# Two feed-forward layers around a gated recurrence: loads from one queue, first statistics ahead of the biases, new orders

**Profile.** How to read it: one execution, slowest core, us unless ns; L and a number is a source line. 1 busy time by engine, 2 the same in 40 slices (tenths; PEclk the granted TensorE clock), 3 DMA queues, 4 the chain that set the end, 5 groups by cost and what they waited for, 6 DMA issues and landing times.

```text
span 249.5 us, 3983 instructions; the slowest of 8 cores (243.2 to 249.5 us)
## 1 busy us (share of the span) xinstructions
PE 224.6 (90%) x1368; PEld 145.5 (58%) x1368; DVE 189.9 (76%) x476; ACT 155.8 (62%) x259; POOL 100.1 (40%) x138
## 2 busy tenths in 40 slices
PE   4681998969899999999999999999999898897894
PEld 4560537649569844485444675446849586565851
DVE  3004277989899899287799899599897994998574
ACT  0222123759409596846979569987989869953620
POOL 1006100884389092971253972407514072162400
PEclk9998599999999999999999999999999999999799
DMA  4999970000000725007030370600126402040206
GB/s 52 235 291 321 341 272 6 0 0 3 1 3 1 161 39 140 0 3 166 2 84 7 81 168 1 147 24 0 31 56 126 128 3 85 3 168 0 87 0 252
DMA packets 11541, 21.75 MB, mean 87 GB/s; under 512 B 1153, under 2 KB 3201, under 8 KB 11266
## 3 DMA queue, kind: packets, MB, share of 16 engines
q1 hardware_dynamic: 10800, 20.98, 30.4%
q10 hardware_dynamic: 722, 0.53, 1.0%
HBM read 9.44 MB, written 4.19 MB: 55 GB/s over the span
## 4 chain that ended last, share of the span: by engine, by line
PE 54%; DVE 14%; ACT 12%; POOL 9%; DMA 5%; issue 3%; ACTq 1%; POOLq 0%; DVEq 0%
PE psum L1368 28%; PE psum L1374 14%; DMA columns_s<-in_columns 5%; PE psum L1350 4%; DVE state L936 4%; POOL norm L383 3%; ACT norm L549 3%; PE psum L1427 2%; PE psum L1465 2%; POOL rstd L360 2%; DVE stats L830 2%; POOL n3l L392 2%; PE psum L1473 2%; DVE resid L848 2%; DVE state L929 1%
## 5 line engine op out<-in xcount | busy, mean ns | idle before, releaser
L355 POOL TENSOR_SCALAR var_eps<-moments 128x4 f32<-128x4 f32 (+1 forms) x15 | 4.2, 283 | 76.1 <-DVE moments L835 75.9
L830 DVE BATCH_NORM_STATS2 stats<-resid 128x6 f32<-128x512 f32 x48 | 31.2, 678 | 0.1
L383 POOL TENSOR_SCALAR norm<-resid,neg_mean,rstd 128x512 f32<-128x512 f32 x32 | 29.8, 968 | 1.1 <-POOL n1l L392 0.2
L392 POOL TENSOR_TENSOR n2l<-cols,n2h 128x512 f16<-128x512 f32 (+1 forms) x20 | 19.4, 1001 | 19.7 <-ACT n2h L557 16.0
L1368 PE MATMUL psum<-n2h,wxl 128*128 128x512 f16 (+1 forms) x80 | 25.8, 336 | 0.0
L1368 PE MATMUL psum<-n2h,wxh 128*128 128x512 f16 (+1 forms) x80 | 25.8, 336 | 0.0
L1368 PE MATMUL psum<-n2h,wal 128*128 128x512 f16 (+1 forms) x80 | 25.4, 337 | 0.0
L1368 PE MATMUL psum<-n2h,wah 128*128 128x512 f16 (+1 forms) x80 | 25.4, 336 | 0.0
L531 ACT ACTIVATE gate<-psum,scales 128x512 f32<-128x512 f32 x16 | 10.9, 690 | 18.6 <-PE psum L1374 15.9
L392 POOL TENSOR_TENSOR n3l<-norm,n3h 128x512 f16<-128x512 f32 (+1 forms) x12 | 11.7, 1000 | 21.4 <-ACT n3h L557 21.4
L491 ACT ACTIVATE tanh_r<-psum,columns_s,scales 128x512 f32<-128x512 f32 (+1 forms) x20 | 13.6, 686 | 10.3 <-PE psum L1374 10.3
(11 more groups left out here) (148 smaller groups left out, 578.4 us busy)
## 6 DMA issues: line engine op xcount, KB each, us to landing
out_x<-resid SPq DMA_DIRECT2D x7, 512.0 KB, 2.8
resid<-in_x SPq DMA_DIRECT2D x3, 1024.0 KB, 18.5
cols<-squares_b SPq DMA_DIRECT2D x12, 256.0 KB, 4.6
norm<-squares SPq DMA_DIRECT2D x12, 256.0 KB, 4.6
norm<-in_w_q SPq DMA_DIRECT2D x4, 256.0 KB, 10.4
resid<-in_x SPq DMA_DIRECT2D x2, 512.0 KB, 14.1
norm<-in_w_out SPq DMA_DIRECT2D x2, 512.0 KB, 14.3
state<-in_w_x SPq DMA_DIRECT2D x1, 1024.0 KB, 22.6
```

Source lines behind the costliest of these rows:

```text
L383: nc.gpsimd.tensor_scalar(to, of, neg_mean[n][:, at:at + 1], rstd[n][:, at:at + 1], ALU.add, ALU.mult).then_inc(normed[n], 1)
L392: nc.gpsimd.tensor_tensor(split_view(nl[n][:, k, :], g), by_token(columns_of(n, g), g, k), split_view(nh[n][:, k, :], g), ALU.subtract).th ...
L830: nc.vector.bn_stats(stats[n][:, at, :], resid[:, at, :]).then_inc(stat[n], 1)
```

**Starting point.**

| | before |
|---|---|
| time, median of 3 runs (lowest to highest) | 250.9 us (250.22 to 253.05) |
| profiled execution: its time, its span on the slowest core | 251.33 us, 249.5 us |
| TensorE matmul busy, whole span | 224.6 us (90%) |
| VectorE, ScalarE, GpSimd busy | 189.9 us, 155.8 us, 100.1 us |
| TensorE busy from 0 to 40 us | 27.70 us |
| TensorE busy from 40 to 80 us | 36.61 us |
| TensorE busy from 80 to 120 us, from 120 to 160 us | 39.79 us, 40.00 us |
| TensorE busy from 160 to 200 us | 39.17 us |
| TensorE busy from 200 to 225 us, from 225 to 250 us | 22.72 us, 18.58 us |
| longest wait of TensorE: first transposes, for GpSimd's normalised rows | 5.6 us |

**Computes.**

```python
x = x + 0.5 * ffn(layernorm(x))      # soft tree of depth 8
x = x + recurrence(layernorm(x))
x = x + 0.5 * ffn(layernorm(x))      # the same weights again

# ffn: q = x Wq^T; gate = sigmoid(q routers^T)        (255 nodes)
#      leaf_prob = product of gate or 1 - gate along each path (256 leaves)
#      out = (leaf_prob leaf_values) Wout^T + Wout_b
# recurrence: r = sigmoid(x Wa^T + ba); i = sigmoid(x Wx^T + bx)
#      a_t = sigmoid(Lam) * exp(-r * log 8); b_t = sqrt(1 - a_t^2) * i * x
#      y_t = a_t * y_(t-1) + b_t
```

**Change tried.** The routers are loaded by one transfer instead of four, first in SyncE's queue; the four loads of Wq become two, with the first rows of `x` between them; ScalarE's queue keeps the columns and the output bias. The loads of the third and the last group of `x` behind the gate weights change places. VectorE takes the first statistics ahead of the work on the biases and the decay, and the scale of W1 ahead of the low parts of the first rows. The orders of all engines are written anew from there on (some hundred lines that move a call by a few places; their first lines are shown). No operation is added or taken away on a compute engine.

```diff
-    ORDER = [("logits1", 0, 0), ("warm", 0), ("warm", 1), ("leaves1", 0, 0), ("warm", 3), ("leaves1", 0, 1),
-             ("ffn1", 0, 0), ("ffn1", 0, 1), ("warm", 2), ("peaks", 0), ("rows1", 1, 0), ("rows1", 1, 1),
+    ORDER = [("logits1", 0, 0), ("warm", 0), ("warm", 2), ("leaves1", 0, 0), ("warm", 3), ("leaves1", 0, 1),
+             ("ffn1", 0, 0), ("ffn1", 0, 1), ("peaks", 0), ("warm", 1), ("rows1", 1, 0), ("rows1", 1, 1),
...
-            load_wq(0)
-            load_wq(1)
-            load(0)
-            load_wq(2)
-            load_wq(3)
-            load_leaves()
-            load_wout(0)
-            load_wout(1)
+            sp.dma_start(routers_t[:, :, 0:NODES], routers).then_inc(loaded_routers, 16)
+            for h in range(2):
+                sp.dma_start(wq_s[:, 2 * h:2 * h + 2, :], w_q[:, 2 * h:2 * h + 2, :]).then_inc(loaded_wq[h], 16)
+                if h == 0:
+                    sp.dma_start(resid[:, rows(0), :], x_t[:, rows(0), :]).then_inc(loaded_x[0], 16)
+            sp.dma_start(leaves_t[:, :, :], leaf_values).then_inc(loaded_leaves, 16)
+            for h in range(2):
                 sp.dma_start(wout_t[:, 2 * h:2 * h + 2, :], w_out[:, 2 * h:2 * h + 2, :]).then_inc(loaded_wout[h], 16)
...
             load_gates()
+            load(4)
             load(3)
-            load(4)
...
         def _(act):
-            for k in range(KD):
-                act.dma_start(routers_t[:, k, 0:NODES], routers[:, k, :]).then_inc(loaded_routers[k], 16)
             act.dma_start(columns_s[:, :, :], columns).then_inc(loaded_cols, 16)
...
             r_gate(0, 0)
-            i_gate(0, 0)
             r_gate(0, 1)
             leaves1_hi(1)
+            i_gate(0, 0)
+            gate_weights_hi(3)
...
+            row_stats(1, 0, 0)
+            row_stats(1, 0, 1)
             halve_biases()
             decay_bias()
-            row_stats(1, 0, 0)
-            row_stats(1, 0, 1)
             row_moments(1, 0)
             w1_peak()
+            w1_scale()
             first_rows_lo(0)
-            w1_scale()
             first_rows_lo(1)
             w1_lo()
-            combine_w2(0)
             for t in range(3):
                 row_stats(1, 1, t)
+            combine_w2(0)
             combine_w2(1)
...
             def w1_products():
+                pe.wait_ge(loaded_routers, 16)
                 pe.wait_ge(routers_padded, 1)
...
                 for k in range(KD):
-                    pe.wait_ge(loaded_routers[k], 16)
-                    pe.wait_ge(loaded_wq[k], 16)
+                    if k % 2 == 0:
+                        pe.wait_ge(loaded_wq[k // 2], 16)
```

More of the change, by code:

```diff
@@ L165, in macaron_kernel @@
         bias_row = cols2[1][0:1, KL * D:(KL + 1) * D]
-        loaded_leaves, loaded_bias, loaded_cols = map(sem, ("loaded_leaves", "loaded_bias", "loaded_columns"))
-        loaded_wq, loaded_routers = ([sem(f"loaded_{w}{k}") for k in range(KD)] for w in ("wq", "routers"))
-        loaded_wout = [sem(f"loaded_wout{k}") for k in range(2)]
+        loaded_routers, loaded_leaves, loaded_bias, loaded_cols = map(sem, (
+            "loaded_routers", "loaded_leaves", "loaded_bias", "loaded_columns"))
+        loaded_wq, loaded_wout = ([sem(f"loaded_{w}{k}") for k in range(2)] for w in ("wq", "wout"))
         loaded_wa, loaded_wx = sem("loaded_wa"), sem("loaded_wx")
@@ L423, in _ @@
             columns_lo(2, 1)
+            columns_lo(1, 3)
             row_scales(2, 2)
-            normalise_row(2, 2, 0)
-            columns_lo(1, 3)
+            for t in range(4):
+                normalise_row(2, 2, t)
             normalise_row(1, 4, 0)
[L428 to L431, removed]
             row_scales(3, 0)
             row_shift(3, 0)
+            normalise_row(1, 4, 1)
             columns_lo(2, 2)
@@ L643, in _ @@
             r_gate(0, 0)
-            i_gate(0, 0)
             r_gate(0, 1)
             leaves1_hi(1)
+            i_gate(0, 0)
+            gate_weights_hi(3)
             rows_hi(1, 2)
             r_decay(0, 0)
-            gate_weights_hi(3)
+            tanh_1(2, 0)
+            i_gate(0, 1)
+            r_decay(0, 1)
             r_gate(0, 2)
-            r_decay(0, 1)
-            i_gate(0, 1)
-            tanh_1(2, 0)
             r_square(0, 0)
             r_decay(0, 2)
+            tanh_1(2, 1)
@@ L656, in _ @@
             r_square(0, 1)
+            r_gate(0, 3)
+            i_gate(0, 2)
+            leaves1_hi(2)
             r_rest(0, 0)
-            tanh_1(2, 1)
-            r_gate(0, 3)
+            r_square(0, 2)
+            r_rest(0, 1)
+            r_rest(0, 2)
             r_decay(0, 3)
[L661 to L665, removed]
+            i_gate(0, 3)
             r_square(0, 3)
-            i_gate(0, 3)
+            r_rest(0, 3)
@@ L668, in _ @@
             columns_hi(2, 1)
-            r_rest(0, 3)
             roots(0)
+            i_gate(1, 0)
             r_gate(1, 0)
-            i_gate(1, 0)
-            r_decay(1, 0)
             r_gate(1, 1)
             columns_hi(1, 3)
-            r_square(1, 0)
-            r_decay(1, 1)
-            r_rest(1, 0)
[L679 to L684, removed]
+            r_decay(1, 0)
@@ L685, in _ @@
+            r_decay(1, 1)
+            r_gate(1, 2)
+            tanh_1(3, 0)
+            i_gate(1, 1)
+            r_square(1, 0)
+            r_decay(1, 2)
+            tanh_1(3, 1)
+            r_square(1, 1)
+            r_square(1, 2)
+            i_gate(1, 2)
+            r_rest(1, 0)
+            norm_row(3, 0, 0)
             r_gate(1, 3)
-            r_square(1, 2)
+            norm_row(3, 0, 1)
+            r_decay(1, 3)
+            leaves1_hi(3)
             r_rest(1, 1)
+            r_square(1, 3)
@@ L688, in _ @@
             r_rest(1, 2)
[L689 to L692, removed]
             r_rest(1, 3)
-            norm_row(3, 0, 0)
             i_gate(1, 3)
-            norm_row(3, 0, 1)
             columns_hi(2, 2)
             roots(1)
+            columns_hi(3, 0)
+            r_gate(2, 0)
+            r_gate(2, 1)
             i_gate(2, 0)
-            r_gate(2, 0)
             r_decay(2, 0)
-            columns_hi(3, 0)
-            r_gate(2, 1)
+            r_gate(2, 2)
@@ L704, in _ @@
+            r_decay(2, 1)
+            i_gate(2, 1)
             r_square(2, 0)
             r_rest(2, 0)
-            r_decay(2, 1)
+            r_square(2, 1)
             columns_hi(1, 4)
-            r_gate(2, 2)
-            i_gate(2, 1)
+            r_rest(2, 1)
+            tanh_3(0, 0)
             r_decay(2, 2)
-            tanh_3(0, 0)
-            r_square(2, 1)
             r_square(2, 2)
-            r_rest(2, 1)
             r_rest(2, 2)
+            i_gate(2, 2)
             tanh_1(4, 0)
-            for c in range(3):
+            for c in range(4):
@@ L718, in _ @@
                 norm_row(3, 1, c)
-            i_gate(2, 2)
             r_gate(2, 3)
-            norm_row(3, 1, 3)
             columns_hi(2, 3)
             r_decay(2, 3)
-            leaves3_hi(0)
             i_gate(2, 3)
@@ L728, in _ @@
             leaves1_hi(4)
+            leaves3_hi(0)
             roots(2)
             r_gate(3, 0)
+            r_gate(3, 1)
+            r_decay(3, 0)
+            r_square(3, 0)
             i_gate(3, 0)
-            r_decay(3, 0)
-            r_gate(3, 1)
+            columns_hi(3, 1)
+            r_decay(3, 1)
             i_gate(3, 1)
             r_gate(3, 2)
-            columns_hi(3, 1)
-            r_decay(3, 1)
+            r_square(3, 1)
+            r_rest(3, 0)
+            r_gate(3, 3)
             r_decay(3, 2)
-            r_square(3, 0)
-            r_gate(3, 3)
+            r_square(3, 2)
             r_decay(3, 3)
-            r_square(3, 1)
-            r_square(3, 2)
+            r_rest(3, 1)
+            r_rest(3, 2)
             tanh_3(1, 0)
-            for c in range(3):
-                r_rest(3, c)
             r_square(3, 3)
+            r_rest(3, 3)
             tanh_3(1, 1)
-            norm_row(3, 2, 0)
-            norm_row(3, 2, 1)
-            r_rest(3, 3)
+            for c in range(4):
+                norm_row(3, 2, c)
             i_gate(3, 2)
-            norm_row(3, 2, 2)
             i_gate(3, 3)
-            norm_row(3, 2, 3)
             columns_hi(2, 4)
-            leaves3_hi(1)
             roots(3)
-            i_gate(4, 0)
             r_gate(4, 0)
@@ L762, in _ @@
             r_square(4, 0)
+            i_gate(4, 0)
             r_gate(4, 1)
+            r_rest(4, 0)
+            r_decay(4, 1)
             r_gate(4, 2)
-            r_decay(4, 1)
+            leaves3_hi(1)
+            columns_hi(3, 2)
             r_square(4, 1)
             i_gate(4, 1)
+            r_decay(4, 2)
             r_gate(4, 3)
-            columns_hi(3, 2)
-            r_rest(4, 0)
-            r_decay(4, 2)
             r_rest(4, 1)
+            r_square(4, 2)
             r_decay(4, 3)
-            r_square(4, 2)
+            r_rest(4, 2)
             r_square(4, 3)
```

(170 more changed lines are left out.)

**After the run.** Change in run time: -3.5%.

The kernel after takes 242.39 us (median of 4 runs, 242.13 to 242.91); runs of the kernel before beside it took 250.22 to 253.05 us. The ratio is 0.9645 (95% interval 0.9571 to 0.9718): 3.5% faster.

The account below looks back on a forecast made before the run. TensorE was taken as bound by a chain at the start, later by its own work. About 5.5 us of wait and some 2 us of clock, partly held back, gave 6 to 7 us, 5 to 6 at the end: 245.3 us (242.0 to 249.0).

Parts of the forecast that it names:

- faster by over 1%: Whole kernel: the time falls by more than 1%; chance 0.75, against 0.20 for within 1% and 0.05 for slower.
- the start's gain reaches the end: TensorE after the start: bound by its own work, so of 6 to 7 us gained 5 to 6 count at the end.
- The statistics ahead of the biases as the cause: VectorE at the start: with statistics first they run during the W1 product and transposes follow at once, about 5.5 us less.
- The wait of 5.55 us ahead of the first transposes: TensorE after the W1 product: idle 5.55 us until GpSimd has normalised the first rows; about 5.5 us to be saved.
- the end of the W1 product, left near 19 us: TensorE at the start: bytes ahead of the last part of Wq stay the same, so the product still ends near 19 us.
- The half clock behind that wait: TensorE, 25 to 31 us: without the idle time, transposes and four W2 passes save some 2 us, part perhaps held back.
- the 6 to 7 that were forecast: Start of the kernel: total gain of 6 to 7 us from the removed wait and the clock.
- The order lists counted as nothing: All engines: the new order lists themselves add no gain, though they may shift waits either way.
- The strongest case against: New orders place late work badly, or VectorE's chain before the first gates stays; TensorE's last groups wait 6 us more; near 252 us.

**Why the prediction was right, and which of its steps failed.**

The prediction was 245.3 us with a range of 242.0 to 249.0; 242.39 us lies inside, and faster by over 1% was the case that it held likeliest. The size was 2.9 us short, and one cause was named wrongly.

The main cause of the outcome is in two parts. The first is where the columns (the table from which VectorE works out the biases and the decay) stood in a load queue: 6 KB behind four router loads landed 12.9 us after issue and held the work on the biases, behind which the first moments stood. With the routers moved to the other queue they land after 2.2 us, and the first logits move from 36.99 to 30.11 us on the slowest cores. The kernel before with only this load moved to the head of its queue, where it lands after 5.5 to 7.7 us, takes 245.54 us (ratio 0.9733). The second is the new orders: from the first logits to the end the cores need 206.91 us in the mean instead of 210.09. The kernel after with the old loads put back takes 245.45 us (ratio 0.9735). The two gains overlap: under the old loads the new orders, with the statistics first, already bring the first logits from 33.56 to 31.16 us in the mean; both together bring them to 28.71 us.

- **That the start's gain reaches the end was right.** From the first gate products to the fourth pair of them TensorE takes 93.46 us in both kernels; it is busy nearly throughout, so what comes earlier stays earlier. Under the old orders it did not arrive whole: with the new loads alone the cores need 210.96 us in the mean from the first logits to the end, 0.87 us more than before, and the clock falls behind 12 of the 8 cores' waits near the end instead of 8.
- **The statistics ahead of the biases as the cause: wrong.** The prediction gave two reasons for the late rows, the columns behind the routers and the place of the statistics, and then let the statistics bring the gain. In the kernel after with the biases put first again the time is 243.04 us (ratio 0.9654 against 0.9645). With the old loads and the statistics first, TensorE still waits 3.29 us for the rows on the slowest core, since the moments stand behind the biases all the same; the first transposes then come only 1.48 us earlier in the mean, near the 1.29 us of the statistics themselves, which no longer stand behind the late columns. The order of VectorE's list could have told: only the statistics moved, not the moments.
- **The wait of 5.55 us ahead of the first transposes counted as about 5.5 us of gain: too much.** The step that failed is the end of the W1 product, left near 19 us. It ends at 20.37 us in the kernel after, as it now waits for a half of Wq and starts at 10.19 us instead of 8.14; the transposes gain 4.44 us.
- **The half clock behind that wait as a second term of some 2 us was right.** From the first transposes to the first logits it is 12.34 us before and 9.90 after, 2.44 us (1.69 in the mean of the cores). Spare matmuls in the idle time alone, with the rows as late as before, give the same 9.9 us on all cores, but only about 1 us of the time. Together the start gained 6.88 us on the slowest core, within the 6 to 7 that were forecast. That sum was partly luck: the wait gave 1.1 us less than was counted, and the clock 0.4 us more.
- **The order lists counted as nothing: wrong, and it is the larger miss.** With the new loads and all old orders the kernel takes 247.46 us (ratio 0.9799): the early start alone is worth some 5 us, as the prediction had it for the end. The other 5 us to 242.39 us come with the new orders. Under the old ones TensorE waits twice for ScalarE's normalised rows near the end, 2.00 and 2.50 us on the slowest core with the new loads, and its clock falls to 0.50 behind each wait; after, those waits are 2.0 us in all and the clock does not fall. Under the new loads the new orders save 4.05 us in the mean from the first logits to the end. Filling the old waits with spare matmuls gave 2.09 of them, by the clock; the other 1.96 go with the shorter waits. The fall near the end stood in the clock row of before, as a slice that reads 7, and was not used.
- **The strongest case against, new orders that place late work badly, went the other way.** The last stretch, from the fourth pair of gate products to the end, shrank from 92.06 to 89.56 us.

What stays open is which moves in the lists shorten the late waits. TensorE's old order put back alone into the kernel after took 267.28 us, with 9.3 us of waits for VectorE's additions of the third layer, so that one list by itself says nothing of its share.

**What to carry to other kernels.**

Before moving instructions about a late value, look at what stands ahead of its load in the same queue: here moving 6 KB from behind 510 KB to the head of their queue gave 2.7% of the time (245.54 us, ratio 0.9733). Then follow the chain past the instruction that moved, to the next one that still stands behind the late value. Where TensorE's clock row dips, look at the wait ahead of it: its price is the wait and, behind it, work at half clock, and spare matmuls in the wait can give back the second part (2.09 us for three waits here).

**What had not been expected of the hardware.**

- The same program starts differently on its 8 cores: in the kernel before the first transposes came between 19.59 and 24.65 us in one execution, so an average core had less to gain (4.85 us) than the slowest one (6.88 us), by which the metric goes.
- Equal waits do not always cost the clock. With the new loads and the old orders TensorE waits 1.75 to 1.78 us on every core for the second group's first rows. The stretch from the first logits to the first gate products was 23.90 to 23.92 us on three cores and 24.85 to 24.96 on the five whose granted clock between 40 and 66 us was 0.93; with the wait in it filled it was 23.89 to 23.92 on all eight.
- Two loads of 512 KB brought Wq no sooner than four of 256 KB: the W1 product ended at 20.37 us instead of 19.10 on the slowest cores, at 18.97 instead of 17.92 in the mean. The size of the loads is not shown to be the reason: with four loads of Wq, and the columns alone moved ahead of the routers, it ended at 18.60 us in the mean.
